# MLP activations in token layout, their fp16 halves transposed by DMA, and norm, state and mix done per token tile

## The diff under test

A unit of work is now a block of 128 tokens by 512 hidden units, four per token tile, 256 in all. The up product has the tokens on the partitions. The bias b1 is added by one more matmul of two rows per block, and the sums of h and h squared come out of ScalarE's accumulator (`accum_out`) as 4 numbers per token. The two fp16 halves of a block are 128 x 1024; one DMA transpose per block, on the SyncE queue, brings them to the layout of the down product, two blocks behind the up product. The operands of the adapters, of the MLP and of the mix are split in token layout and then transposed in the same way (480 transposes of 128 x 1024 fp16 in all: 256 hidden blocks, 192 adapter and MLP operands, 32 for the mix). The hidden norm, the phi norm, the state step and the mix run per token tile, a few slots after the tile. Wt is split once and stays in SBUF. TensorE has no transposes and no product with ones any more. The loop over groups of four layers is unrolled.

```diff
+def place_front(m):
+    b = 16 * (m - 1)
+    at = lambda c, *events: SLOT[b + c].extend(events)
+    at(0, ("T", 0, m, 0), ("T", 0, m, 1))
+    at(1, ("T", 0, m, 2), ("T", 0, m, 3), ("CW", 2 * m))
+    at(2, ("XB", 0, m, 0))
+    at(3, ("D", 0, m), ("XG", 0, m, 0))
+    for j in range(NT):
+        at(4 + j, ("U", 0, m, j))
+        if j + 1 < NT:
+            at(4 + j, ("XB", 0, m, j + 1), ("XG", 0, m, j + 1))
+        at(5 + j, ("T", 1, m, j))
+    at(8, ("CW", 2 * m + 1))
+    at(9, ("XB", 1, m, 0))
+    at(10, ("D", 1, m), ("XG", 1, m, 0))
+    for j in range(NT):
+        at(11 + j, ("U", 1, m, j))
+        if j + 1 < NT:
+            at(11 + j, ("XB", 1, m, j + 1), ("XG", 1, m, j + 1))
+        at(12 + j, ("T", 2, m, j))
+    if m > 0:
+        at(0, ("LV", 2 * m))
+    at(2, ("LR", 2 * m + 1))
+    at(8, ("LV", 2 * m + 1))
+    if m + 1 < L:
+        at(9, ("LR", 2 * m + 2))
+def place_lap(m):
+    b = 16 * (m - 2)
+    at = lambda c, *events: SLOT[b + c].extend(events)
+    at(1, ("LX", m))
+    for r, (c, d) in enumerate(((8, 9), (9, 10), (14, 15), (15, 16))):
+        at(c, ("LP", m, r))
...
+def place_tile(n):
+    l, j = divmod(n, NT)
+    at = lambda c, *events: SLOT[NT * n + c].extend(events)
+    if j == 0:
+        at(2, ("AB", l))
+    at(4, ("SA", n))
+    at(6, ("PA", n))
+    at(7, ("PB", n))
+    if l % EVERY == 1:
+        at(8, ("T", 3, l, j))
+    if is_mix(n):
+        at(8, ("T", 4, l, j), ("XS", n))
+        at(10, ("MX", n))
+        at(11, ("MA", n))
+        at(12, ("MB", n))
+for _m in range(L):
...
+        wts = sb("wts", [P, 2, 2 * NT, D], F16)
...
+            def turn(t, m, j):
+                i = TURN[t, m, j]
+                sp.wait_ge(tlo_done, i + 1)
+                if t < 2:
+                    dst = ft[:, :, :, j * P:(j + 1) * P]
+                    wait(sp, dn_done, m * 2 + t)
+                elif t == 2:
+                    dst = x3t[:, :, :, j * P:(j + 1) * P]
+                    if m == 0:
+                        sp.wait_ge(s_w1l, NT)
+                    else:
+                        sp.wait_ge(w1_done, 16 * (m - 1) + FB * (j + 1))
+                elif t == 3:
+                    dst = ctp[:, :, :, j * P:(j + 1) * P]
+                    sp.wait_ge(s_wsl, FC)
+                    wait(sp, mx_done, (m // EVERY - 1) * NT + j + 1)
+                else:
+                    dst = ctq[:, j % 2]
+                    sp.wait_ge(s_wtl, 2)
+                    wait(sp, mx_done, m // EVERY * NT + j - 1)
+                sp.dma_start_transpose(dst.rearrange("p u k q -> p (u k) q"),
+                                       hl[:, i % 2].rearrange("p u d -> p (u d)")).then_inc(xt_ld[i % 2], 16)
+            def turn_hidden(q):
+                sp.wait_ge(lo_done, q + 1)
+                wait(sp, w2_done, q - 3)
+                sp.dma_start_transpose(ht[:, q % 4].rearrange("p u k q -> p (u k) q"),
+                                       hs[:, q % 2].rearrange("p u d -> p (u d)")).then_inc(ht_ld[q % 4], 16)
...
-            def gelu_step(n, c):
-                act.wait_ge(w1_done, n + 1)
-                act.activation(hp[:, c % 2], hp[:, c % 2], ACT.Gelu, bias=b1c[:, c:c + 1],
-                               scale=1.0 / WS).then_inc(gelu_done, 1)
-            def hi_step(l, n, c):
-                act.wait_ge(gelu_done, n + 1)
-                wait_split_free(act, l, c)
-                copy(hs[:, c % 2, 0], hp[:, c % 2], hi_done)
-                wait(act, sumsq_done, n)
-                act.activation(sq[:, :], hp[:, c % 2], ACT.Square).then_inc(sq_done, 1)
...
+            def hidden(q):
+                n, fc = divmod(q, FB)
+                b, h = q % 2, hp[:, q % 2]
+                act.wait_ge(w1_done, q + 1)
+                wait(act, hsum_done, n - 1)
+                act.activation(h, h, ACT.Gelu, scale=1.0 / WS, accum_out=hst[:, n % 2, 0, fc:fc + 1])\
+                   .then_inc(gelu_done, 1)
+                act.wait_ge(gelu_done, q + 1)
+                if q >= 2:
+                    act.wait_ge(ht_ld[(q - 2) % 4], 16 * ((q - 2) // 4 + 1))
+                copy(hs[:, b, 0], h, hi_done)
+                act.activation(junk[:, :], h, ACT.Square, accum_out=hst[:, n % 2, 1, fc:fc + 1]).then_inc(sq_done, 1)
+            def event(e):
...
-            def lo(it, c):
-                n, b = it.l * FC + c, c % 2
-                dve.wait_ge(hi_done, n + 1)
-                dve.wait_ge(sq_done, n + 1)
-                wait_split_free(dve, it.l, c)
-                stt(hs[:, b, 1], hp[:, b], 1.0, hs[:, b, 0], ALU.mult, ALU.subtract, lo_done)
...
+            def hidden(q):
+                dve.wait_ge(hi_done, q + 1)
+                dve.wait_ge(sq_done, q + 1)
+                stt(hs[:, q % 2, 1], hp[:, q % 2], 1.0, hs[:, q % 2, 0], ALU.mult, ALU.subtract, lo_done)
...
-            def add_h(it, c):
-                n = it.l * FC + c
-                if c == 0:
-                    wait(dve, stats_done, it.l)
-                    dve.tensor_copy(hsum[:, 0], hp[:, 0]).then_inc(sum_done, 1)
                 else:
-                    dve.wait_ge(sum_done, n)
-                    dve.tensor_tensor(hsum[:, 0], hp[:, c % 2], hsum[:, 0], ALU.add).then_inc(sum_done, 1)
-            def add_h2(it, c):
-                n = it.l * FC + c
-                if c == 0:
-                    dve.tensor_copy(hsum[:, 1], sq[:, :]).then_inc(sumsq_done, 1)
-                else:
...
                 if e[0] == "T":
-                    t, j = e[1:]
-                    i = m * 12 + 4 * t + j
+                    _, t, m, j = e
+                    i = TURN[t, m, j]
                     dve.wait_ge(thi_done, i + 1)
-                    dst = x3t if t == 2 else ft
-                    cols = slice(j * P, (j + 1) * P)
-                    stt(dst[:, 1, :, cols], fp[:, bank].rearrange("p (k q) -> p k q", k=NT), 1.0, dst[:, 0, :, cols],
-                        ALU.mult, ALU.subtract, tlo_done)
+                    stt(hl[:, i % 2, 1], turn_src(t, m, j), 1.0, hl[:, i % 2, 0], ALU.mult, ALU.subtract, tlo_done)
...
+                if e[0] == "SA":
+                    n = e[1]
+                    l, j = divmod(n, NT)
+                    dve.wait_ge(gelu_done, NT * n + NT)
+                    dve.wait_ge(sq_done, NT * n + NT)
+                    dve.tensor_reduce(hsum, hst[:, n % 2], AX.X, ALU.add).then_inc(hsum_done, 1)
+                    s_free(n)
+                    dve.wait_ge(ab_done, l + 1)
+                    stt(s[:, j], s[:, j], coef[:, l, 5:6], abe, ALU.mult, ALU.add, sb_done)
+                    dve.wait_ge(hsum_done, n + 1)
+                    stt(hsq, hsum[:, 0:1], -WS * WS / F / F, hsum[:, 0:1], ALU.mult, ALU.mult, hsq_done)
+                    dve.wait_ge(hsq_done, n + 1)
+                    wait(dve, rh_done, n * 2)
+                    stt(hvar, hsum[:, 1:2], WS * WS / F, hsq, ALU.mult, ALU.add, hvar_done)
+                if e[0] == "PA":
+                    n = e[1]
+                    dve.wait_ge(rh_done, n * 2 + 2)
+                    dve.wait_ge(w2_done, FB * (n + 1))
+                    wait(dve, s_done, n - 1)
+                    if n >= 2 and is_mix(n - 2):
+                        dve.wait_ge(ms_done, nth_mix(n - 2) + 1)
+                    stt(y4[:, n % 2], phi[:, n % 2], rh, crow, ALU.mult, ALU.add, y2_done)
+                    dve.wait_ge(y2_done, n + 1)
+                    dve.bn_stats(bnp, y4[:, n % 2]).then_inc(bnp_done, 1)
+                    wait(dve, rsp_done, n * 3)
+                    aggr(mvp, bnp, bnp_done, n + 1, mvp_done)
+                    dve.wait_ge(mvp_done, n + 1)
+                    stt(y4[:, n % 2], y4[:, n % 2], mvp[:, 0:1], g2r, ALU.subtract, ALU.mult, tp_done)
+                if e[0] == "PB":
+                    n = e[1]
+                    j = n % NT
+                    dve.wait_ge(tp_done, n + 1)
+                    dve.wait_ge(sb_done, n + 1)
+                    dve.wait_ge(rsp_done, n * 3 + 3)
+                    stt(s[:, j], y4[:, n % 2], rsp, s[:, j], ALU.mult, ALU.add, s_done)
...
+            def up_block(q):
+                n, fc = divmod(q, FB)
+                l, j = divmod(n, NT)
+                if fc == 0:
+                    wait_turn(pe, 2, l, j)
+                if q == 0:
+                    pe.wait_ge(s_w1l, NT)
+                    pe.wait_ge(s_b1, 1)
+                wait(pe, lo_done, q - 1)
+                cols, h = slice(fc * D, (fc + 1) * D), hp[:, q % 2]
                 for k in range(NT):
-                    last = pe.transpose(bank[:, k * P:(k + 1) * P], src(k), ident[:, :])
-                last.then_inc(done, 1)
-            ks = [(k, k) for k in range(NT)]
-            def up_chunk(l, c):
-                n = l * FC + c
-                if c == 0:
-                    pe.wait_ge(tlo_done, l * 12 + 12)
-                    if isinstance(l, int):
-                        pe.wait_ge(s_w1l, NT)
-                wait(pe, sum_done, n - 1)
```

(154 more changed lines are left out.)

969 lines of the change are left out of this document (370 added, 599 removed), and 17 rows, old and new, of tables (FRONT, PREPARE_0).

## The computation

```python
# per batch item m (16 items, 512 tokens x 512 channels), all in float32
x = x + laplacian_step(x, zX[m], zY[m], zR[m])            # reflect-padded stencil along rows and columns
x = x + LN(x + relu(x @ Wd1 + bd1) @ Wu1 + bu1) * g + b   # adapter 1, weights gathered by itok_B_0_6[m]
x = x + LN(x + relu(x @ Wd2 + bd2) @ Wu2 + bu2) * g + b   # adapter 2, weights gathered by itok_B_0_8[m]
# then a recurrence over the 16 items l with state s [512 tokens, 512 channels]
h   = LN(gelu(x[l] @ W1 + b1)) * g1 + be1                 # hidden width 2048
phi = LN(h @ W2 + b2) * g2 + be2
s   = (1 - a[l]) * s + a[l] * phi                         # a = sigmoid(alpha)
if (l + 1) % 4 == 0:                                      # "mix", 4 times in all
    s = LN(gelu(concat([s, s_of_layer(l - 2)]) @ Wt + bt)) * gt + bet
out[l] = x[l] + s
```

## Baseline

| | |
|---|---|
| time, median of 3 runs | 2075.49 us (2071.95 to 2076.38) |
| span of the profiled execution | 2069.3 us |
| mean granted TensorE clock of the profiled execution | 0.945 |
| TensorE matmul busy | 1849.7 us (89%) |
| VectorE busy | 1695.9 us (82%) |
| ScalarE busy | 796.6 us (38%) |
| GpSimd busy | 1038.0 us (50%) |
| moved by DMA | 104.92 MB, mean 51 GB/s |

### One profiled run, no edit

The page is one execution under the profiler, slowest core; times in us unless marked ns, Lnnn a source line. Parts: engine busy times, 40 slices in busy tenths (PEclk is TensorE's granted clock), DMA queues, the critical chain, the costliest instruction groups (busy, mean ns, idle before and its releaser), DMA issues. The chain is left out here.

```text
span 2069.3 us, 27614 instructions
## 1 busy us (share of the span) xinstructions
PE 1849.7 (89%) x8692; PEld 884.1 (43%) x8692; DVE 1695.9 (82%) x2454; ACT 796.6 (38%) x1355; POOL 1038.0 (50%) x1089
## 2 busy tenths in 40 slices
PE   2588999999989799999999889999998989999995
PEld 1144444444444344444444444444444434444444
DVE  5879889797988989788887888878797798976746
ACT  2264333333344233433334343344344424443332
POOL 3767464463724557354643556446372464733303
PEclk9789999999999899999999989999998989999997
DMA  8111111102021110211111021110202102010100
GB/s 280 26 56 51 47 56 47 51 26 77 26 67 36 53 45 26 92 32 47 57 47 31 26 68 57 46 52 26 77 26 67 36 25 73 26 57 26 36 6 21
DMA packets 83960, 104.92 MB, mean 51 GB/s; under 512 B 16996, under 2 KB 49764, under 8 KB 81124
## 3 DMA queue, kind: packets, MB, share of 16 engines
q1 hardware_dynamic: 64516, 88.44, 13.4%
q10 hardware_dynamic: 19296, 14.68, 2.2%
HBM read 86.32 MB, written 16.78 MB: 50 GB/s over the span
## 5 line engine op out<-in xcount | busy, mean ns | idle before, releaser
L1048 PE MATMUL phi<-w2s,hs 128*128 128x512 f16 x3072 | 736.3, 389 | 60.8 <-DVE hs L734 60.6
L1016 PE MATMUL hp<-x3t,w1s 128*128 128x512 f16 x3072 | 726.9, 389 | 8.6 <-DVE hsum L757 6.6
L1048 PEld LDWEIGHTS phi<-w2s,hs 128*128 128x128 f16 x3072 | 300.8, 100 | 413.2 <-DVE hs L734 78.9
L1016 PEld LDWEIGHTS hp<-x3t,w1s 128*128 128x128 f16 x3072 | 307.1, 100 | 394.0 <-issue 39.3
L547 ACT ACTIVATE hp<-hp,b1c 128x512 f32<-128x512 f32 x256 | 169.5, 662 | 792.5 <-PE hp L1016 792.5
L734 DVE SCALAR_TENSOR_TENSOR hs<-hp,hs 128x512 f16<-128x512 f32 x256 | 175.3, 685 | 109.6 <-ACT sq L555 53.8
L418 POOL TENSOR_TENSOR rs<-mv,eps 128x1 f32<-128x1 f32 x128 | 24.4, 190 | 389.0 <-DVE mv L739 389.0
L766 DVE TENSOR_TENSOR hsum<-hsum,sq 128x512 f32<-128x512 f32 x240 | 199.1, 830 | 0.0
L555 ACT ACTIVATE sq<-hp 128x512 f32<-128x512 f32 x256 | 152.9, 597 | 117.5 <-DVE hsum L766 117.5
L734 DVE SCALAR_TENSOR_TENSOR xr<-y,rs,xr 128x512 f32<-128x512 f32 x128 | 194.8, 1522 | 4.0 <-POOL rs L418 4.0
L757 DVE TENSOR_TENSOR hsum<-hp,hsum 128x512 f32<-128x512 f32 x240 | 162.6, 677 | 0.0
(11 more groups left out here) (106 smaller groups left out, 2379.3 us busy)
## 6 DMA issues: line engine op xcount, KB each, us to landing
xin<-in_x SPq DMA_DIRECT2D x16, 1024.0 KB
out<-xr SPq DMA_DIRECT2D x52, 256.0 KB, 3.5
wraw<-in_L_cond_W SPq DMA_DIRECT2D x32, 256.0 KB, 3.0
wtr<-in_L_cond_Wt ACTq DMA_DIRECT2D x32, 256.0 KB, 2.9
xin<-in_x SPq DMA_DIRECT2D x32, 252.0 KB
wraw<-in_L_cond_down_w SPq DMA_DIRECT2D x16, 256.0 KB, 2.9
wraw<-in_L_cond_up_w SPq DMA_DIRECT2D x16, 256.0 KB, 3.1
vec<-in_L_cond_up_b SPq DMA_DIRECT2D x16, 256.0 KB, 3.9
```

Of the source, the lines that this page charges most:

```text
L1016: last = pe.matmul(out_, lhs(u, a), rhs(v, b), start=(q == 0 and t == 0), stop=(q == n - 1 and t == 2))
L1048: last = pe.matmul(phi[:, j], hs[:, c % 2, u, j * P:(j + 1) * P], w2s[:, v, c], start=(c == 0 and t == 0), stop=(c == FC - 1 and t == 2))
```

## On the chip

The kernel now needs 1.8% more time.

The changed kernel takes 2107.19 us (median of 4 runs, 2104.65 to 2111.95), the kernel before on the same occasions 2073.72 us. The ratio is 1.0178, with a 95% interval of 1.0151 to 1.0204: the change made the kernel 1.8% slower. The forecast was 1885 us, between 1800 and 2040 us. The profiled execution took 2111.95 us, its span is 2110.2 us, at a mean granted clock of 0.929.

The account below looks back on a forecast made before the run. TensorE was taken to bound the kernel: its busy time falls from 1849.7 to about 1718 us, plus 159 us idle gives 1877 us, and new waits in dense slots bring 1885 us, between 1800 and 2040 us.

Parts of the forecast that it names:

- TensorE bounds the kernel, so what it is spared comes off the time.: Where the change acts, TensorE was taken as the bound: busy 372 of 400 us from 1500 to 1900 us, VectorE 337.
- The idle time of the start stays, the down product's wait for VectorE's halves (hs) goes, 159 us of idle are left.: Of TensorE's 220 us idle, the down product's 60.8 us wait should go; the rest, mostly the start, 159 us, should stay.
- The DMA transposes were taken to stay hidden: In their one queue, 480 transposes have 3.9 us each; hidden ones, overlapping like plain transfers, have about 12 us until use.
- TensorE's work falls by 132 us: 158 for transposes and 39 for ones, less 65 for the bias.: TensorE's busy time: 960 transposes (158 us) and ones products (38.6 us) go, 272 bias matmuls add 65 us.
- The start stays.: At the kernel's start, TensorE's idle time should remain, as most of the 159 us of idle left.
- VectorE falls to about 1350 us and stays below TensorE.: VectorE loses its running sums, 199.1 + 162.6 us, ending near 1350 us, below TensorE.
- The rival: In the one queue, transposes do not overlap, each over 4.2 us; at 4.5 us, time near 2200 us; slower had chance 0.16.

## Review

### Why the prediction was wrong

The forecast was 1885 us, faster with a chance of 0.82, and the kernel became 1.8% slower, 2107 us. **The main cause of the measured outcome is the order of SyncE's queue.** The transposes that TensorE used to do itself are now DMA transposes in one queue that issues in order, behind loads and behind stores that wait for GpSimd, and the operands of the adapters and the mix come late. The same kernel with four adapter loads per item and the result stores issued one slot later, behind the transposes, took 2026.4 us, 0.980 of the kernel before, against 1.018: moving those issues took off 78 us, with the same transposes, bytes and matmuls. The loads account for 44 us of it (whether by standing ahead of the transposes or by their 0.75 MB in flight beside them is open), the stores for 34 us, with SyncE's standing before them down from 162 to 15 us. A second loss, 63 us, lies in the start and the first layer, and only part of it is explained. Either of the two is larger than the 34 us that the change cost in the end; without the start's loss the 15 layers behind were already 23 us faster than before.

- **TensorE bounds the kernel, so what it is spared comes off the time.** This step failed. With 256 bias matmuls left out of the changed kernel, 105 us of TensorE's pace, the time fell by 28 us only (2076.8 us), and TensorE's waits for DMA transposes grew from 14 to 38 us for the hidden blocks and from 170 to 189 us for the adapters. In the kernel before TensorE was the busiest engine; in the changed one a chain of split, issue, landing and next split sets the pace in each layer's first slots.

- **The idle time of the start stays, the down product's wait for VectorE's halves (hs) goes, 159 us of idle are left.** This is the step that missed by most: the idle time was 329 us. 127 us of them lie ahead of the first down product, where it was 67 us before. The wait of the down product did fall, from 61 to 15 us. The DMA transposes were taken to stay hidden, because one should land in 3.5 us (the store's time) and a hidden block has some 12 us from split to use. A transpose landed in 3.1 us, no slower than assumed. But the forecast did not price what stands ahead of a transpose in its queue, nor the operands of the adapters and the mix. SyncE stood 113 us in 47 waits before stores and had four more loads to issue ahead of the last two transposes of an item's first operand (ft), so from 300 us on the adapter's product waited 8.4 to 11.2 us in 11 of the items, and each wait was followed by 12 matmuls that began at the lower clock level, 4.3 to 5.3 us for 2.75 us. The mix waited another 65 us.

- **TensorE's work falls by 132 us: 158 for transposes and 39 for ones, less 65 for the bias.** The direction held, the sizes did not: it fell by about 27 us. The profile's busy time fell by 69 us, but it is made of modelled lengths, and the pace is read from the starts. The forecast divided busy time by the count. Read from start to start, four transposes took 0.43 us in the stream (0.11 us each, not 0.165), and one bias matmul with two rows 0.41 us (not 0.24), where a full one takes 0.216 us. The ones products were sized about right, 36 us. 103 + 36 - 112 = 27 us. The Trainium skill, in "TensorE: Matmul & The Clock Gate", section "Back-to-back issue gap", gives N / 2.4 + 2.5 ns as the warm gap of an isolated matmul, about 216 ns for 512 columns, and about 131 ns for one in a stream of weight loads and matmuls. The full matmuls here are such a stream, and their spacing agrees with the first figure and not with the second (2.59 us for 12). For the two-row one, the Trainium skill's page "TensorEngine Tiling (Array Packing)", section "Key Properties", says that changing the tiling mode drains TensorE. The trace shows the bias matmul 0.10 us late behind the full ones and the next product 0.10 us late behind it, which would fit if the two-row matmul runs in another mode, but no run here had a bias of 128 rows, so that reading is not shown.

- **The start stays.** It got 57 us longer up to the first down product (177.9 for 120.4 us), in three places. 12.5 us are lost up to the first adapter's projection (52.7 for 40.2 us), where ScalarE stood 12.3 us at the issue of two loads of W2 ahead of its first splits. With these loads issued behind the first splits, the halves were ready 8 us earlier, but the last transpose, issued beside the loads, held the queue for 5.8 us, ft was there at 56.1 us and not at 52.7 us, and the time did not change (2107.5 us). Another 25.5 us are lost between the projections of the first and the second adapter (59.6 for 34.1 us). ScalarE waited 14.8 us there for the load of b1. In the same run that load was issued earlier and b1 split later, and the stretch was 7 us shorter; what makes the rest is open. The last 23 us are lost between the first up and the first down product. The whole of W2 must be ready for the first token tile, where its preparation used to be spread over the first layer: with a quarter of it prepared, the first down product came 16 us earlier, 12 of them in this stretch, and the time was 9 us less (2094.3 us). That the chain of item 0 has DMA transposes in it does not by itself account for the loss: the stretch from the second adapter's projection to the first up product has one too, and it took 34.2 us in the changed kernel and 37.8 us before.

- **VectorE falls to about 1350 us and stays below TensorE.** It fell from 1696 to 1430 us and is not the bound. It missed by 80 us, of which 73 us are one term: the split of xr from SBUF, which replaces the split from PSUM, takes 1.25 us in the mean, not 0.68 us, 128 times.

- **The rival, that the transposes fill the queue by themselves at over 4.2 us each, with 2200 us,** is not what happened. They took 1.24 us of the queue each in the median, some 630 us in all. The Trainium skill, in "Advanced Engine Details and Errata", section "X-Bar Transpose (TRN2)", says that transpose DMAs are as fast as regular ones. Landing agrees nearly (3.1 us, against 2.5 us for a store of the same 256 KB). The issue does not: a plain DMA took 0.35 us of SyncE's queue. 78 us of the time came from the place in the queue. With these loads and stores moved TensorE still waited 72 us for the adapters' operand, the kernel's first wait not counted, and what sets this is open.

- With the loads and stores moved, the forecast's direction was right: 0.980 of the kernel before. Its size was not, even then: 40 us instead of 190.

### What to carry to other kernels

When work moves from a compute engine to a DMA queue, price the queue as one more in-order engine: list what stands ahead of each urgent transfer, and whether any of it waits for a slow producer. Stores and prefetches belong behind urgent transfers of the same slot, and one line of the schedule can be worth more than the work saved (44 us here, against 27). Take the price of an instruction in a dense stream from the spacing of starts, not from busy time by count, and look at the start on its own when a new layout needs all of a weight at once.

### What the runs showed of the hardware

- A DMA transpose of 128 x 1024 fp16 from SBUF to SBUF took 1.24 us of the issuing queue and landed 3.1 us after issue, in the main part of the kernel. In the run with the loads of W2 issued behind the first splits, one transpose beside those 4 MB held the queue for 5.8 us, though those loads had been issued from ScalarE's queue. The trace agrees with a sentence of the Trainium skill, in "DMA: Bandwidth & Descriptors", section "Issuing engines are not separate DMA queues": DMAs of the scalar, sync and gpsimd engines "will ultimately run on the same 16 DMA engines and interleave with each other".
- The 480 transposes made some 500,000 packets of under 512 B more and took the DMA share from 14% to 47% between 1500 and 1900 us. At the start of one layer it was 93% for 9 us, and two transposes issued there landed after 5.1 and 5.4 us, not 3.1.
- A float32 transpose of 128 x 128 on TensorE took 0.11 us of its stream, and a matmul of 2 rows by 512 columns 0.41 us, nearly twice one of 128 rows.
- ScalarE stood 12.3 us in its queue at the issue of two 1 MB loads behind six others.
